# Moving one subtraction in the expert stage and one set of transposes in the attention stage

## The chip, the cores and the metric

The kernel runs on one core of one Trainium2 chip. The time is device microseconds of that core for one execution. TensorE does the matrix products and transposes into PSUM banks, VectorE (DVE) and ScalarE (ACT) read these banks and do elementwise work, GpSimd (POOL) does elementwise work on SBUF alone and issues gathers, SyncE (SP) issues the other transfers. Each engine works through its own queue in order, and queues meet through semaphores only.

## The reference, cut to what matters

32 sequences of 100 tokens, width 512 (3200 rows), with a context of 361 rows for each sequence. Two layers, each a cross attention and a feed-forward part:

- layer 0, attention: a decayed running sum over the projected context, whose mean over time comes to one summary row per sequence; it is added to the normalised rows and normalised again.
- layer 0, feed-forward: a router picks 2 of 16 experts for each row (at most 256 rows an expert); an expert is `(silu(x Wg) * (x Wu)) Wd` with Wg, Wu 512 x 352 and Wd 352 x 512; a shared expert of width 704 runs on all rows.
- layer 1, attention: queries, new keys and new values from the 100 rows; keys and values of the 361 context rows are the context itself; softmax over 461 keys, then the output projection.
- layer 1, feed-forward: gate, up and down products of width 2048, with rows, weights and hidden values rounded in blocks of 32 (a scale for each block, 8-bit floats).

All products are held to float32 accuracy: each operand is split into a high bfloat16 half and a low one (the value less the high half), and three products high x high, high x low, low x high are summed in PSUM.

## The kernel before, in words

Five phases run one after the other: `summary_phase`, `route_phase`, `expert_phase`, `attention_phase`, `mx_phase`. Within a phase each engine has a loop of its own, written out by hand; the order of the calls in it is the order of its queue. The change touches two of them.

**Expert stage** (`expert_phase`, one turn `part(t, k)` for each of 16 experts, on every engine). TensorE multiplies the 256 gathered rows by the gate and up weights of expert t in three pieces of the 352 columns (128, 128, 96; L1280), turns the rows of the next expert (L1246), a tile of the last stage's down weights and a piece of the attention weights (L1255, L1263), and then makes the down product (L1300) from the three pieces of the gated block. The gated block goes piece by piece: ScalarE SiLU (L1140), VectorE product with the up half (L1217), ScalarE high half (L1145), VectorE low half (L1223). Before TensorE may start the next expert's gate product it needs both halves of that expert's gate weights (n = 0) and up weights (n = 1): ScalarE copies the high half (`split`, L1101), VectorE subtracts to get the low half (`split`, L1195), 128 x 1408 elements each. In ScalarE's queue the high half of the next gate weights already stands behind the second piece (m = 1), the high half of the next up weights behind the third piece and the copy of the slots (L1127). In VectorE's queue both low halves stand behind the third piece and the copy of the slots (L1204). VectorE also rounds a tile of the last stage's down weights in three parts between the pieces (`mx_piece`, L93 to L111, L1191), and GpSimd makes the low half of the down weights (L1083, L1084) and the product with the scale (L1090).

**Attention stage** (`attention_phase`, one turn for each batch b of 32; queries and new keys are projected for two batches at a time). TensorE's queue in a turn: attended values of b-1 (`attend`, L1813), scores of b (`score`, L1828), transposes of a 128 x 512 weight tile for the last stage (`turn_tile`, L1861), output projection of b-1 (`output`, L1841), transposes of the probabilities (`turn_prob`, L1852), transposes of the normalised rows of b+2 (`turn_rows`, L1761), new values of b+1 (`new_values`, L1795), and in odd b the projection of the next pair (`project`, L1780, 96 matmuls). The weight tile is rounded by VectorE (L93, L95, L97, L1641, L1647, L1650, L1655) and scaled back by GpSimd (L1495, L1498, which `turn_tile` waits for). Its transposes are evicted by ScalarE (high half, L1559) and VectorE (low half, L1660); `project` waits for that low half, since it writes the same PSUM banks. `output` waits for the high (ScalarE, L1553) and low half (VectorE, L1678) of the attended values, `turn_prob` for the exponentials (ScalarE, L1583), which wait for the maximum (VectorE, L1719, L1722), `turn_rows` for VectorE's normalised rows (L1622). ScalarE's queue in a turn is: attended high half, context values, new values, exponentials, probabilities' high half (L1586, L1587), rows' high half (L1527), tile's high half (L1559); VectorE takes the low halves in the same order (L1731, L1733, L1628, L1660).

Of the kernel before, what the change touches and what calls it, by code (L numbers as in the profile page):

```python
# [21 lines left out]
E, I, CAP = 16, 352, 256  # L22
# [34 lines left out]
def repeat(eng, steps, count, body, unroll=1, head=0, tail=0):  # L57


    start = max(head, unroll)  # L60
    for t in range(start):
        n0 = steps.n
        body(t, t % unroll)
        per = steps.n - n0
    end = start + (count - start - tail) // unroll * unroll
    if end > start:
        n1 = steps.n
        with eng.Fori(start, end - unroll + 1, unroll) as t:
            steps.base = (t - start) * per
            for k in range(unroll):  # L70
                body(t + k if k else t, k)
        steps.base, steps.n = 0, n1 + (end - start) * per
    for t in range(end, count):
        body(t, t % unroll)


def later(t, n):

    return not isinstance(t, int) or t >= n
# [11 lines left out]
def mx_scales(dve, st, src, amax, scale, inv):  # L91

    st.did(dve.tensor_reduce(amax, blocks(src), axis=AX.X, op=ALU.max, apply_absolute_value=True))  # L93
    st.settle()
    st.did(dve.tensor_scalar(scale, amax, 1.0 / FP8_MAX, MX_EPS, ALU.mult, ALU.max))  # L95
    st.settle()
    st.did(dve.reciprocal(inv, scale))  # L97
    st.settle()


def mx_round(dve, st, src, inv, r, m, done=None):


    st.did(dve.tensor_tensor(blocks(r), blocks(src), wide(inv, MXB), ALU.mult))  # L104
    st.settle()
    st.did(dve.tensor_scalar(m.bitcast(U32), r.bitcast(U32), 0x7F800000, 0xFFFFFFFF,  # L106
                             ALU.bitwise_and, ALU.bitwise_and))
    st.settle()
    st.did(dve.tensor_scalar(m, m, 2.0 ** -6, 1.5 * 2.0 ** 20, ALU.max, ALU.mult))  # L109
    st.settle()  # L110
    ins = dve.tensor_tensor(r, r, m, ALU.add)  # L111
    if done is None:
        st.did(ins)
        st.settle()
    else:
        ins.then_inc(done, 1)
# [281 lines left out]
def last_of(t, count):  # L398
    return isinstance(t, int) and t == count - 1
# [558 lines left out]
def expert_phase(nc, g, w_gate, w_up, w_down, down2, squares, slots_d, eout_d, down_d):  # L958
# [5 lines left out]
    with ExitStack() as es:  # L964
# [40 lines left out]
        with nc.Block() as block:  # L1005
# [159 lines left out]
            @block.vector  # L1165
            def _(dve):
                st = Steps(dve, dve_c)

                def mx_low(t, k):
                    dve.wait_ge(wT_hi, t + 1)  # L1170
                    lo, hi = (dnT[k][:, h, :, :].rearrange("p c i -> p (c i)") for h in (LO, HI))
                    dve.tensor_tensor(lo, bank[6][:, :], hi, ALU.subtract).then_inc(wT_lo, 1)

                def squares_low(t):
                    dve.wait_ge(sq_hi, t + 1)
                    lo, hi = (wT[:, h, :, :, bass.ds(t * 32, 32)].rearrange("p c n i -> p (c n) i")
                              for h in (LO, HI))
                    dve.tensor_tensor(lo, bank[7][:, :].rearrange("p (a i) -> p a i", i=32), hi,
                                      ALU.subtract).then_inc(sq_lo, 1)

                def mx_piece(t, k, n):

                    if n == 0:
                        dve.wait_ge(wst_in, t * 16 + 16)
                        if later(t, 1):
                            dve.wait_ge(dq_done, t)
                        mx_scales(dve, st, wstage[:, :], wamax[:, :], wscale[:, :], winv[:, :])
                    if n == 1:
                        mx_round(dve, st, wstage[:, :], winv[:, :], wr[:, :], wm[:, :])
                    if n == 2:  # L1190
                        dve.tensor_tensor(wr[:, :], wr[:, :], wm[:, :], ALU.subtract).then_inc(round_done, 1)  # L1191

                def split(t, k, n):
                    dve.wait_ge(gu_hi, 2 * t + n + 1)
                    dve.tensor_tensor(gu[k][:, LO, n, :, :].rearrange("p c i -> p (c i)"),  # L1195
                                      gu_raw[k][:, n, :, :].rearrange("p c i -> p (c i)"),
                                      gu[k][:, HI, n, :, :].rearrange("p c i -> p (c i)"),
                                      ALU.subtract).then_inc(gu_lo, 1)

                def slots_of(t, k):  # L1200
                    dve.wait_ge(xs_ps, 2 * t + 2)
                    if later(t, 2):
                        dve.wait_ge(gu_ps, 3 * t - 3)
                    dve.tensor_copy(xsT[k][:, :, :, P:CAP].rearrange("p h c q -> p (h c) q"),  # L1204
                                    bank[3][:, :].bitcast(BF16).rearrange("p (c q) -> p c q", q=P)
                                    ).then_inc(xsT_done_v, 1)
                for n in range(2):
                    split(0, 0, n)
                slots_of(0, 0)

                def part(t, k):
                    for m, (_, rows) in enumerate(IC):
                        dve.wait_ge(silu_done, 3 * t + m + 1)
                        if later(t, 1) or m >= 2:
                            dve.wait_ge(hT_hi, 3 * t + m - 1)
                            dve.wait_ge(hT_lo, 3 * t + m - 1)
                        dve.tensor_tensor(h[(k + m) % 2][0:rows, :], act_g[(k + m) % 2][0:rows, :],  # L1217
                                          bank[(k + m) % 2][0:rows, CAP:2 * CAP], ALU.mult).then_inc(h_done, 1)
                        mx_piece(t, k, m)
                        dve.wait_ge(hT_hi, 3 * t + m + 1)  # L1220
                        if later(t, 1):
                            dve.wait_ge(out_ps, 2 * t)
                        dve.tensor_tensor(hT[0:rows, LO, m, :], h[(k + m) % 2][0:rows, :], hT[0:rows, HI, m, :],  # L1223
                                          ALU.subtract).then_inc(hT_lo, 1)
                    if not last_of(t, E):
                        slots_of(t + 1, 1 - k)
                        for n in range(2):
                            split(t + 1, 1 - k, n)
                    if later(t, 1):
                        mx_low(t - 1, 1 - k)  # L1230
                        squares_low(t - 1)
                    dve.wait_ge(round_done, t + 1)
                repeat(dve, st, E, part, unroll=2, tail=2)
                mx_low(E - 1, 1)
                squares_low(E - 1)
# [74 lines left out]
def attention_phase(nc, g, ctx, gate2, up2, xs_d, pick_d, eout_d, x3_d):  # L1310
# [15 lines left out]
    with ExitStack() as es:  # L1326
# [51 lines left out]
        with nc.Block() as block:  # L1378
# [376 lines left out]
            def _(pe):  # L1755
                def turn_rows(n):
                    pe.wait_ge(xn_done, n + 1)
                    if n >= 1:
                        pe.wait_ge(xg_lo, n)
                    for c in range(DC):  # L1760
                        ins = pe.transpose(bank[6][:, c * S:(c + 1) * S], xn[:, c * P:(c + 1) * P],  # L1761
                                           ident[0:S, 0:S])
                    ins.then_inc(x_ps, 1)
# [92 lines left out]
                def turn_tile(n):  # L1856
                    pe.wait_ge(w_dq, n + 1)
                    if n >= 2:
                        pe.wait_ge(w_lo, n - 1)
                    for c in range(DC):  # L1860
                        ins = pe.transpose(bank[4 + n % 2][:, c * P:(c + 1) * P], wq_[n % 2][:, c * P:(c + 1) * P],  # L1861
                                           ident[:, :])
                    ins.then_inc(w_ps, 1)
# [5 lines left out]
                for b in range(B):  # L1869
                    t, i = b // NB, b % NB  # L1870
                    if b >= 1:
                        attend(b - 1)
                    if i == 0:
                        pe.wait_ge(qk_lo, t * 8 + 8)
                    score(b)
                    turn_tile(b)
                    if b >= 1:
                        output(b - 1)
                    turn_prob(b)
                    if b + NB < B:  # L1880
                        turn_rows(b + NB)
                    if i == 0:
                        new_values(b + 1)
                    elif b + 1 < B:
                        new_values(b + 1)
                        project(t + 1)
# [308 lines left out]
```

## Time and profile before

| | us |
|---|---|
| median of 3 runs | 2251.08 (2250.08 to 2251.82) |
| the profiled execution | 2247.67 |
| its span | 2245.8 |
| TensorE matmuls busy | 1933.5 (86%) |
| VectorE busy | 1514.7 (67%) |
| ScalarE busy | 582.7 (26%) |
| GpSimd busy | 830.2 (37%) |
| granted TensorE clock, mean | 0.941 of full speed |

Times in rows are microseconds from the start of the span. The granted clock (PEclk) of a stretch is a mean of two levels, 2.4 GHz (1.00) and 1.2 GHz (0.50). The expert stage runs from about 566 to 810 us, the attention stage from about 825 to 1430 us. An idle time in square brackets in a row is that of the engine in front of the instruction, with the releaser that ended it. `xN` is a count of merged instructions. Some instructions start before the one in front of them on the same engine has ended in the records.

### The profile page before, as it was taken

The page shows a single profiled execution, that of the slowest core. Times are in us where ns is not written, and L with a number is a line of the kernel's source. Part 1 is how long each engine was busy: PE and PEld are TensorE (multiplying, and loading weights), DVE is VectorE, ACT ScalarE, POOL GpSimd, SP SyncE. Part 2 cuts the span into 40 slices and gives each one's busy share as a digit, 9 for nine tenths or more (in the row PEclk, how much of TensorE's full clock was granted, in tenths as well). Part 3 has the DMA queues.
Part 4 walks back from the last instruction along what each step waited for, and adds up shares of the span by engine and source line. Part 5 has one row for each costly group of instructions (what it writes and reads, how often), then busy time and mean ns, then how long its engine had stood idle before and what let it go on. Part 6 is the DMA issues. An engine that isn't in the chain of part 4 may idle for free. (4 is left out here: it accounts for less than half of the span.)

```text
span 2245.8 us, 36387 instructions
## 1 busy us (share of the span) xinstructions
PE 1933.5 (86%) x12995; PEld 1174.0 (52%) x13071; DVE 1514.7 (67%) x2603; ACT 582.7 (26%) x1149; POOL 830.2 (37%) x665
## 2 busy tenths in 40 slices
PE   3528989998799938888888888599999999999998
PEld 1215456455677726676777767344444444444443
DVE  1176667752688856877777777377777777777774
ACT  0121222121566623333333333111111111111110
POOL 0154333430232344545555554133333333333332
PEclk8858999999899978999999999899999999999999
DMA  9662412220888865656565654233323233332322
GB/s 320 202 225 93 141 64 102 77 72 24 283 276 271 253 169 130 156 130 149 137 160 122 155 133 89 77 85 71 70 65 75 61 70 69 71 65 61 70 62 51
DMA packets 360950, 278.29 MB, mean 124 GB/s; under 512 B 249414, under 2 KB 278086, under 8 KB 360592
## 3 DMA queue, kind: packets, MB, share of 16 engines
q1 hardware_dynamic: 350704, 255.40, 42.6%
q0 software_dynamic: 10144, 21.53, 3.3%
q8 instruction: 65, 1.06, 0.2%
q14 instruction: 37, 0.30, 0.0%
HBM read 164.32 MB, written 60.34 MB: 100 GB/s over the span
## 5 line engine op out<-in xcount | busy, mean ns | idle before, releaser
L2138 PE MATMUL bank<-gateT,xqT 128*128 128x512 bf16 x1150 | 268.8, 383 | 25.6 <-DMA xqT<-mxb 20.9
L2138 PE MATMUL bank<-upT,xqT 128*128 128x512 bf16 x1200 | 275.4, 379 | 0.0
L2152 PE MATMUL bank<-downT,mhT 128*128 128x512 bf16 x1200 | 269.5, 382 | 6.6 <-DMA mhT<-hb 6.6
L2138 PEld LDWEIGHTS bank<-gateT,xqT 128*128 128x128 bf16 x1200 | 118.1, 99 | 167.7 <-DMA xqT<-mxb 20.9
L2019 POOL TENSOR_TENSOR hq<-hr,hscale 128x1024 f32<-128x1024 f32 x50 | 95.6, 1911 | 292.8 <-DVE hr L2100 292.8
L2152 PEld LDWEIGHTS bank<-downT,mhT 128*128 128x128 bf16 x1200 | 117.9, 98 | 150.3 <-DMA mhT<-hb 7.1
L2138 PEld LDWEIGHTS bank<-upT,xqT 128*128 128x128 bf16 x1200 | 117.5, 98 | 141.9 <-issue 0.6
L2090 DVE TENSOR_TENSOR hraw<-mact,bank 128x512 f32<-128x512 f32 x100 | 68.4, 684 | 129.5 <-ACT mact L2053 129.5
L2053 ACT ACTIVATE mact<-bank 128x512 f32<-128x512 f32 x100 | 59.3, 593 | 325.0 <-PE bank L2138 325.0
L1280 PE MATMUL bank<-xsT,gu 128*128 128x256 bf16 (+1 forms) x1152 | 130.5, 275 | 14.9 <-DVE gu L1195 14.0
L1780 PE MATMUL bank<-xgT,wT 128*128 128x200 bf16 x1536 | 135.9, 251 | 1.6 <-DVE xgT L1628 1.3
L1780 PEld LDWEIGHTS bank<-xgT,wT 128*128 128x128 bf16 x1536 | 132.6, 98 | 7.8 <-issue 5.1
L1280 PEld LDWEIGHTS bank<-xsT,gu 128*128 128x128 bf16 (+1 forms) x1152 | 117.0, 107 | 32.0 <-issue 21.3
L1477 POOL TENSOR_TENSOR V<-arow,V 128x512 bf16<-128x512 f32 (+1 forms) x96 | 127.8, 1356 | 13.1 <-ACT V L1547 13.1
L2022 POOL TENSOR_TENSOR hb<-hq,hb 128x1024 bf16<-128x1024 f32 x50 | 106.5, 2130 | 64.8 <-ACT hb L2049 64.8
L877 PE MATMUL bank<-xT,gs 128*128 128x384 bf16 (+3 forms) x720 | 114.8, 312 | 9.8 <-DVE hs L705 8.8
L877 PE MATMUL bank<-xT,us 128*128 128x384 bf16 (+3 forms) x720 | 112.2, 308 | 0.0
L1841 PE MATMUL bank<-wT,oT 128*100 128x512 bf16 x384 | 110.3, 449 | 1.2 <-ACT oT L1553 1.2
L893 PE MATMUL bank<-ds_,hsT 128*128 128x512 bf16 (+1 forms) x440 | 103.1, 385 | 1.5 <-issue 0.6
L393 POOL TENSOR_SCALAR arstd<-amv 100x1 f32<-100x1 f32 x32 | 15.1, 473 | 234.4 <-DVE amv L1614 234.4
L2049 ACT ACTIVATE hb<-hq 128x1024 bf16<-128x1024 f32 x50 | 52.7, 1055 | 180.8 <-POOL hq L2019 180.8
L877 PEld LDWEIGHTS bank<-xT,gs 128*128 128x128 bf16 (+1 forms) x720 | 71.6, 103 | 48.2 <-issue 15.1
(246 smaller groups left out, 3586.1 us busy)
## 6 DMA issues: line engine op xcount, KB each, us to landing
crow<-in_ctx SPq DMA_DIRECT2D x32, 512.0 KB, 7.1
arow<-in_ctx SPq DMA_DIRECT2D x32, 512.0 KB, 5.4
gu_raw<-in_L_ffn_w_gate SPq DMA_DIRECT2D x16, 704.0 KB
gu_raw<-in_L_ffn_w_up SPq DMA_DIRECT2D x16, 704.0 KB
slots_d<-zeros SPq DMA_DIRECT2D x4, 2048.0 KB, 13.7
xs<-slots_d SPq DMA_DIRECT2D x16, 512.0 KB, 4.7
down_raw<-in_L_ffn_w_down SPq DMA_DIRECT2D x16, 512.0 KB
eout_d<-eo SPq DMA_DIRECT2D x32, 256.0 KB, 2.1
```

The costliest lines, as they stand in the source:

```text
L877: ins = pe.matmul(bank[2 * (q % 2) + v][0:rows_, 0:tn * P].rearrange("r (t q) -> r t q", q=P), w_[:, w, c, i0:i0 + rows_], xT[:, t0:t0 + t ...
L893: ins = pe.matmul(bank[4 + j % 3][:, :], hT[0:rows_, a, c, j * P:(j + 1) * P], ds_[0:rows_, w, c, :], start=n == 0, stop=n == 17)
L1280: ins = pe.matmul(bank[(k + m) % 2][0:rows, u * CAP:(u + 1) * CAP], gu[k][:, w, u, c, i0:i0 + rows], xsT[k][:, a, c, :], start=n == 0, sto ...
L1477: pool.tensor_tensor(v[0:rows, r, LO, :], rows_of[0:rows, r, :], v[0:rows, r, HI, :], ALU.subtract).then_inc(v_lo, 1)
L1780: ins = pe.matmul(bank[4 + q % 4][:, 0:NB * S], wT[:, h, c, w, (q % DC) * P:(q % DC + 1) * P], xgT[u][:, a, c, :], start=n == 0, stop=n == 11)
L1841: ins = pe.matmul(bank[3][0:S, :], oT[:, a, c, :], wT[:, h, c, WO, :], start=n == 0, stop=n == 11)
L2019: pool.tensor_tensor(blocks(hq[j][:, :]), blocks(hr[:, :]), wide(hscale[:, :], MXB), ALU.mult).then_inc(hdq_done, 1)
L2022: pool.tensor_tensor(hb[j][:, LO, :], hq[j][:, :], hb[j][:, HI, :], ALU.subtract).then_inc(hq_lo, 1)
L2053: act.activation(act_g[v][:, :], bank[v][:, :], ACT.Silu).then_inc(silu_done, 1)
L2090: dve.tensor_tensor(hraw[:, v * D:(v + 1) * D], act_g[v][:, :], bank[2 + v][:, :], ALU.mult).then_inc(h_done, 1)
L2138: ins = pe.matmul(bank[2 * u + v][:, :], xqT[k][:, a, c, :], w[:, h, c, i0:i0 + D], start=n == 0, stop=n == 11)
L2152: ins = pe.matmul(bank[6 + k][:, :].rearrange("p (r q) -> p r q", r=4), hT[j][:, a, c, :], downT[:, h, 2 * j + c // 4:16:4, c % 4, :], sta ...
```

## The change

Two edits. In the expert stage VectorE's low half of the next gate weights is taken behind the second piece of the gated block, and only that of the up weights stays behind the copy of the slots. In the attention stage TensorE's transposes of the weight tile move from behind the scores to behind the transposes of the rows, in front of the new values.

```diff
@@ expert_phase, VectorE, part(t, k) @@
                         dve.tensor_tensor(hT[0:rows, LO, m, :], h[(k + m) % 2][0:rows, :], hT[0:rows, HI, m, :],
                                           ALU.subtract).then_inc(hT_lo, 1)
+                        if m == 1 and not last_of(t, E):
+                            split(t + 1, 1 - k, 0)
                     if not last_of(t, E):
                         slots_of(t + 1, 1 - k)
-                        for n in range(2):
-                            split(t + 1, 1 - k, n)
+                        split(t + 1, 1 - k, 1)
@@ attention_phase, TensorE, loop over b @@
                     score(b)
-                    turn_tile(b)
                     if b >= 1:
                         output(b - 1)
                     turn_prob(b)
                     if b + NB < B:
                         turn_rows(b + NB)
+                    turn_tile(b)
                     if i == 0:
                         new_values(b + 1)
```

## Rows read from the trace of the kernel before

**Rows 1.** Windows of the expert stage: stretch, its length, busy time by engine, PEclk.
```profile
572.10:793.35 221.25, 205.74 (x1687) 161.16 (x1702) 175.27 (x282) 137.95 (x222) 66.02 (x45) 0.99 0.84 266
588.59:793.35 204.76, 190.93 (x1582) 150.27 (x1596) 165.22 (x265) 128.87 (x209) 61.63 (x42) 1.00 0.83 262
676.48:690.90 14.42, 13.64 (x113) 10.76 (x115) 11.56 (x20) 8.94 (x15) 4.41 (x3) 1.00 0.83 277
```

**Rows 2.** Waits, both stages: who waited for whom, us, times, longest.
```profile
PE bank L1861 <- POOL awq L1498: 64.3, 29, 2.5
...
PE bank L1280 <- DVE gu L1195: 14.0, 15, 1.3
```

**Rows 3.** Timeline, one expert turn: start, us, engine, line, what.
```profile
674.64 1.61 DVE L1195 TENSOR_TENSOR gu<-gu_raw,gu 128x1408 bf16<-128x1408 f32 x1
...
676.17 0.68 DVE L1172 TENSOR_TENSOR dnT<-bank,dnT 128x512 bf16<-128x512 f32 x1
...
676.49 8.03 PE L1280 MATMUL bank<-xsT,gu 128*128 128x256 bf16 x72 [1.13 <-DVE gu L1195]
...
683.13 1.36 ACT L1101 ACTIVATE gu<-gu_raw 128x1408 bf16<-128x1408 f32 x1
...
685.40 0.41 DVE L1217 TENSOR_TENSOR h<-act_g,bank 96x256 f32<-96x256 f32 x1
...
686.34 3.84 PE L1300 MATMUL bank<-dn,hT 128*128 128x512 bf16 x17
...
687.07 1.36 ACT L1101 ACTIVATE gu<-gu_raw 128x1408 bf16<-128x1408 f32 x1
687.27 3.40 DVE L1195 TENSOR_TENSOR gu<-gu_raw,gu 128x1408 bf16<-128x1408 f32 x2
```

**Rows 4.** Windows of attention: pairs at full clock, with a fall; batches 2 to 29.
```profile
928.24:963.57 35.33, 30.57 (x317) 25.04 (x314) 28.71 (x55) 12.14 (x30) 19.15 (x18) 1.00 0.61 147
963.57:1000.19 36.62, 32.26 (x316) 25.83 (x314) 28.70 (x55) 12.14 (x30) 19.12 (x18) 0.95 0.62 142
...
891.57:1403.73 512.16, 449.53 (x4372) 360.25 (x4370) 401.68 (x757) 170.00 (x420) 263.97 (x249) 0.96 0.59 136
```

**Rows 5.** Timeline, start of the expert stage: ScalarE's high half, VectorE's low half.
```profile
566.07 1.38 ACT L1101 ACTIVATE gu<-gu_raw 128x1408 bf16<-128x1408 f32 x1 [30.93 <-DMA gu_raw<-in_L_ffn_w_gate]
...
567.48 1.62 DVE L1195 TENSOR_TENSOR gu<-gu_raw,gu 128x1408 bf16<-128x1408 f32 x1 [13.03 <-ACT gu L1101]
```

**Rows 6.** Timeline of batch 4 (even, full clock; starts at 928.24), VectorE and TensorE.
```profile
932.43 0.57 DVE L1678 TENSOR_TENSOR oT<-bank,oT 128x400 bf16<-128x400 f32 x1
...
935.19 1.04 DVE L1622 TENSOR_SCALAR axn<-xrow,amv,arstd 100x512 f32<-100x512 f32 x1
...
938.02 0.37 DVE L1731 TENSOR_TENSOR pT<-bank,pT 128x200 bf16<-128x200 f32 x1
...
933.32 0.66 PE L1861 MATMUL bank<-ident,awq 128*128 128x128 f32 x4 [2.48 <-POOL awq L1498]
933.81 2.75 PE L1841 MATMUL bank<-wT,oT 128*100 128x512 bf16 x12
936.40 0.52 PE L1852 MATMUL bank<-ident,prob 100*128 100x100 f32 x4
...
937.11 2.75 PE L1795 MATMUL bank<-wT,xgT 128*100 128x512 bf16 x12
```

**Rows 7.** Timeline of batch 5 (odd): tile's low half, projection's start.
```profile
952.40 0.68 DVE L1660 TENSOR_TENSOR upT<-bank,upT 128x512 bf16<-128x512 f32 x1
...
953.23 1.02 PE L1780 MATMUL bank<-xgT,wT 128*128 128x200 bf16 x10
```

**Rows 8.** Timeline of batch 6 (even, starts at 963.57), with a fall of the clock.
```profile
973.42 0.52 PE L1852 MATMUL bank<-ident,prob 100*128 100x100 f32 x4
...
974.65 0.37 DVE L1731 TENSOR_TENSOR pT<-bank,pT 128x200 bf16<-128x200 f32 x1 [1.33 <-ACT pT L1587]
```

**Rows 9.** Timeline of batch 7 (odd), behind a batch with a fall.
```profile
983.28 0.66 PE L1861 MATMUL bank<-ident,awq 128*128 128x128 f32 x4 [1.85 <-POOL awq L1498]
```

## The prediction

> **What bounds the kernel now.** The page's first table has TensorE busy for most of the span and VectorE for two thirds; which of them sets the time differs by stage, so the two stages that the diff touches are read one by one: windows first, then the waits, then the timeline of one turn of each loop.
>
> *Expert stage.* From the first gate matmul of expert 0 to that of expert 15 pass 221.25 us, 15 turns. All but the first take 204.76, 14.63 on average, and the one that I read closely 14.42 [rows 1]; the turns go by a shorter and a longer kind. TensorE waits once per turn, for VectorE's low half of the gate/up weights: 14.0 us over 15 times [rows 2]. The timeline of a turn [rows 3] shows the loop. TensorE starts at 676.49. VectorE's third product (L1217) follows at 685.40, 8.91 us later. Both low halves (L1195) come last in VectorE's queue, 3.40 us for the two, and end at 690.67; 0.23 us later TensorE starts again. VectorE has no idle time between its first product and the end of the low halves, so this loop is VectorE's work, and TensorE's wait is what is left over.
>
> *Attention.* TensorE waits 64.3 us over 29 batches for GpSimd's dequantized weight tile (L1861 for L1498) [rows 2]. That looks like the prize, 2.2 us a batch. But two batches take 35.33 us at a granted clock of 1.00, 36.62 with one fall of the clock [rows 4]: 14 pairs (batches 2 to 29) take 512.16, that is 14 x 35.33 = 494.6 and 17.5 for falls. Ten of these pairs' even batches and three of their odd ones hold a fall, read from one window per batch. In the batch at full clock, VectorE works without a gap from the end of the projection to the next one.
>
> **The change, part 1: the low half taken earlier.** Nothing is added or removed; one L1195 moves in front of VectorE's third product. VectorE's own work until the last low half is the same, so there is nothing to win from the order alone. What is new is a detour over ScalarE. The high half of the up weights (L1101, 687.07) runs behind ScalarE's copy of that third product and its copy of the slots, 1.67 us after the product starts [rows 3]. Today it is long under way when VectorE gets to it, because the gate's low half lies in between. Step by step, for one turn:
> - third product 8.91 us after TensorE's start, as now (that start is held by the second piece's SiLU and by VectorE's queue);
> - the moved low half in front of it: 674.64 to the next instruction at 676.17, 1.53 us [rows 3]. Its own input (high half of the gate weights, L1101 at 683.13, ends 684.49) is there before 685.40, so no wait;
> - the up weights' high half starts 1.67 us after the product; VectorE's low half follows a start on ScalarE by 1.41 us where it waits for it (566.07 to 567.48) [rows 5];
> - that low half 1.61 us, then 0.24 us to TensorE (674.64 + 1.61 = 676.25 to 676.49) [rows 3].
> Sum: 8.91 + 1.53 + 1.67 + 1.41 + 1.61 + 0.24 = 15.37 us a turn, 0.96 over this turn's 14.41. The longer kind has VectorE held up early in the turn until GpSimd's subtraction of the down weights ends; in the changed order ScalarE's copies in front of that come earlier relative to TensorE's start, so I let both kinds end at 15.37. Fourteen turns at 15.37 are 215.2; the first takes its time now plus 0.96, and the whole window now is 221.25 with the first turn 16.49 of it: 215.2 + 17.45 - 221.25 = **+11.4 us**. If the longer kind keeps what it has over this turn (14 x 0.21), +14.3; if the wait for ScalarE were a third shorter than I read, +7. The third product, the third piece's copies and so the last down matmuls come 1.5 us later. TensorE starts the eighteen down matmuls at 686.34 and needs 3.84 us; the last third, which reads the third piece, comes about 2.5 us in, at 688.9, or 3.5 us behind the product's start. Product, copy and low half need about 1.4 us (three instructions of 0.4 us with their hand-overs), and 2.0 are left, so nothing is added there. Behind the new wait in VectorE's queue stand two PSUM evictions for other tiles, which nobody waits for within 1 us. SyncE's loads go out behind the same signals, later with the turn. TensorE's wait grows to 1.7 us a turn, 2.8 in the first, where I put 0.8 us for one fall of the clock: **+12** in all.
>
> **Part 2: the tile's transposes.** They move from in front of the output projection to behind the row transposes; the count and the queues of the others stay. In a batch at full clock [rows 6]: TensorE has stood idle for 2.48 us when the tile comes at 933.32. Without it the output projection starts when VectorE's low half of the attended rows is there (932.43 + 0.57 = 933.00), about 933.08 against 933.81 (the tile's 0.49 behind 933.32), 0.73 earlier; the transposes of the probabilities move from 936.40 to 935.67. The row transposes then wait for the normalised rows (935.19 + 1.04 = 936.23), 936.29 or so; the two sets of transposes take 0.35 and 0.49, and the new values start at 937.13 against 937.11. So **at full clock nothing is won**: the wait for GpSimd turns into a wait for VectorE. The projection of an odd batch starts 0.15 us behind VectorE's low half of the weight tile (952.40 + 0.68 = 953.08 to 953.23) [rows 7], and VectorE's queue is unchanged.
>
> What changes is the price of a fall. Today one in an even batch moves the probabilities' transposes from 8.16 to 9.85 us after the batch's start, 1.69 late (973.42 against 936.40), and VectorE's low half of them from 9.78 to 11.08, 1.30 late: 0.39 us of slack, 1.3 us paid [rows 6, 8]. Now they start 0.73 earlier, slack 1.12, so a fall costs 1.69 - 1.12 = 0.57. And the idle stretch in front shrinks, from 2.48 to 2.24 in an even batch; in an odd one behind a slow one it is 1.85 now [rows 9] and 1.6 then. Falls stand today in 10 of 14 even batches and 3 of 14 odd ones; I take 8 and 0. 8 x 0.57 = 4.6 instead of 17.5, and about 1 us more in batch 1, which holds one now: **-14 us**. Bounds: -18.5 with no fall left, 0 with the falls and their price as they are, above zero where the falls spread.
>
> The Trainium skill (TensorE: Matmul & The Clock Gate, Part 4: PE-mode transpose) says that transposes don't count as work to the clock gate in the way matmuls do. By that the four tile transposes belonged to the idle stretch, which would shrink by 0.7 us and not by 0.24, with fewer falls left than I take: some 2 us more gain, an estimate. The same page (Why this matters for your kernels) speaks against part 2: drops are to be avoided by keeping idle gaps under some 3 us. By it neither the present gaps of 2.5 us nor the new ones cause falls, part 2 wins nothing, and the sum is +12. The trace has 1.2 GHz behind idle stretches of 2.48 us [rows 8], so it disagrees.
>
> **Sum.** +12 - 14 = -2 us. The profiled execution took 2247.67 us, span 2245.8; the median of the three is 2251.08, and the difference is applied to that: **2249 us**. My error in each part is some 3 us.
>
> **Rivals.**
> 1. *The falls stay.* The clock goes on falling behind 2.2 us of idle as often as now, and the slack is eaten by ScalarE, whose copies of probabilities, rows and tile now come in a bunch. Price: part 2 is 0 to -3, so +9 to +12, 2260 to 2263, slower. It decides from the point where more than about 10 of 28 batches pay over 1.2 us. For it: 2.24 is near 2.48. Against: odd batches fall rarely. A second way here is that the falls have another cause than the idle stretch and simply stay, part 2 at 0, 2263: 0.03 of the chance, since the one shown stands behind 2.48 us of idle. The 3 us rule of the Trainium skill's page on TensorE would speak for that way.
> 2. *The clock falls in the expert stage.* TensorE's wait grows to 1.7 us in every turn, near the 1.85 that gave falls in 3 of 10 odd batches; a fall costs up to 1.5 us there. Four to eight falls: +6 to +12 more, 2255 to 2261. Against: the fall comes behind a wait in no turn now.
> 3. *No detour.* If ScalarE's high half of the up weights were ready in time, part 1 would be 0 or give back the 0.2 us by which the two low halves together are longer today than twice one of them (3.40 against 2 x 1.61) [rows 3]: up to -3. With part 2: 2234 to 2237. Against: the order in ScalarE's queue is unchanged and the signal it needs comes 1.5 us later.
>
> **Chances.** Forecast case 0.57 (2244 to 2255 by itself), rival 1 0.18, rival 2 0.13, rival 3 0.12. About 0.2%, 4.5 us, is what can be told from no change. The forecast case gives faster 0.18, same 0.35, slower 0.04; rivals 1 and 2 slower 0.27 and same 0.04; rival 3 faster 0.12. So faster 0.30, same 0.39, slower 0.31. Range 2240 to 2262: it leaves out most of rival 3 and the top of rival 1.
>
> **What would show it.** Right: turns of 15.4 us in the expert stage and TensorE waiting about 1.7 us for L1195 in each; VectorE idle about 1.1 us in front of the up weights' low half; pairs of batches at 35.3 to 36 us; the output projection waiting for the attended rows (L1678), no wait of L1861 for GpSimd. Wrong in part 1: turns of 14.4 to 14.9. Wrong in part 2: pairs of 36.6 us and more as often as now, or full-clock pairs under 35.3.

## The result and the profile after

The changed kernel takes 2271.1 us, median of 8 runs (2250.13 to 2280.02), against 2251.26 us (2248.56 to 2255.43) before: the ratio is 1.008, 95% interval 1.0049 to 1.0111, slower by 20 us. I had forecast 2249 with a range to 2262. The profiled execution took 2270.06 us, span 2268.1, mean granted clock 0.934. The spread is new as well: the eight runs lie 30 us apart where those of the kernel before lie 7 apart. The run of 2250.13 has a granted clock of 0.942, the one of 2276.64 has 0.930.

The windows of the two stages, of the kernel after (stretch, length, busy time of TensorE, weight loads, VectorE, ScalarE, GpSimd, granted clock, DMA share, GB/s), answering [rows 1] and [rows 4]:

```profile
574.07:823.50 249.43, 222.54 (x1687) 169.76 (x1703) 164.97 (x282) 137.62 (x224) 65.95 (x45) 0.92 0.74 236
659.69:676.74 17.05, 15.30 (x113) 11.62 (x114) 11.09 (x20) 9.23 (x17) 4.39 (x3) 0.90 0.77 238
744.93:760.31 15.38, 13.64 (x113) 10.75 (x114) 11.23 (x20) 9.23 (x17) 4.40 (x3) 1.00 0.80 257
928.10:1426.44 498.34, 441.77 (x4372) 355.36 (x4370) 401.77 (x757) 173.43 (x420) 264.08 (x249) 0.98 0.61 140
999.42:1035.35 35.93, 32.39 (x316) 25.71 (x314) 28.69 (x55) 12.30 (x30) 19.13 (x18) 0.95 0.65 145
1035.35:1070.69 35.34, 30.92 (x316) 25.10 (x314) 28.72 (x55) 12.45 (x30) 19.15 (x18) 1.00 0.61 147
```

The first line is the fifteen expert turns: 249.43 us against 221.25, 28.2 more, where I had put 12. The second and third are two of these turns. One takes 15.38 us at full clock, which is the 15.37 of the forecast; the other takes 17.05 at a granted clock of 0.90, and ten of the fifteen turns are of this kind (an eleventh fall stands behind them, in the last expert's own turn). The sum for this window is 11.4 us, as forecast without falls, and 10 x 1.67 = 16.7, together 28.1. The fourth line is attention's batches 2 to 29: 498.34 us against 512.16, 13.8 less, where I had put 13 for these batches. The last two are a pair of batches with a fall of the clock, 35.93 (36.62 before), and one without, 35.34 (35.33).

The timeline of the kernel after over an expert turn with a fall (start, us, engine, line, what, idle time before it and its releaser; lines behind the inserted ones have numbers one higher than in the kernel before, so the gate and up product is L1281 here):

```profile
659.70 9.70 PE L1281 MATMUL bank<-xsT,gu 128*128 128x256 bf16 x72 [1.69 <-DVE gu L1195]
...
664.85 0.42 DVE L1217 TENSOR_TENSOR h<-act_g,bank 128x256 f32<-128x256 f32 x1 [4.19 <-ACT act_g L1140]
...
670.28 1.62 DVE L1195 TENSOR_TENSOR gu<-gu_raw,gu 128x1408 bf16<-128x1408 f32 x1
...
671.82 0.41 DVE L1217 TENSOR_TENSOR h<-act_g,bank 96x256 f32<-96x256 f32 x1
...
673.49 1.36 ACT L1101 ACTIVATE gu<-gu_raw 128x1408 bf16<-128x1408 f32 x1
674.88 1.63 DVE L1195 TENSOR_TENSOR gu<-gu_raw,gu 128x1408 bf16<-128x1408 f32 x1 [1.12 <-ACT gu L1101]
...
676.75 0.50 PE L1281 MATMUL bank<-xsT,gu 128*128 128x256 bf16 x3 [1.69 <-DVE gu L1195]
```

and over a turn without one:

```profile
744.94 8.03 PE L1281 MATMUL bank<-xsT,gu 128*128 128x256 bf16 x72 [1.69 <-DVE gu L1195]
...
748.42 0.42 DVE L1217 TENSOR_TENSOR h<-act_g,bank 128x256 f32<-128x256 f32 x1 [2.52 <-ACT act_g L1140]
```

These are to be held against [rows 3]. VectorE now stands idle for 1.12 us in front of the low half of the up weights, until ScalarE's high half: the new wait, where the steps had it. TensorE's idle stretch at the end of the turn is 1.69 us (2.00 in the first turn), against 0.73 in the short turns and 1.13 to 1.16 in the long ones before. Behind it the gate and up product takes 9.70 us in the one turn and 8.03 in the other: 1.67 us lost at 1.2 GHz. It is lost at the head of the chain that sets the turn, since VectorE's first product comes 5.15 us behind TensorE's start (664.85) and not 3.48 (748.42), and all that follows is late by the same 1.67.

Attention, the kernel after, an even batch with a fall and its neighbour without, answering [rows 6] and [rows 8]:

```profile
1003.62 0.57 DVE L1679 TENSOR_TENSOR oT<-bank,oT 128x400 bf16<-128x400 f32 x1
1004.29 4.45 PE L1842 MATMUL bank<-wT,oT 128*100 128x512 bf16 x12 [2.27 <-issue]
...
1008.58 0.52 PE L1853 MATMUL bank<-ident,prob 100*128 100x100 f32 x4
...
1009.80 0.37 DVE L1732 TENSOR_TENSOR pT<-bank,pT 128x200 bf16<-128x200 f32 x1 [0.65 <-ACT pT L1588]
```

```profile
1040.23 2.76 PE L1842 MATMUL bank<-wT,oT 128*100 128x512 bf16 x12 [2.27 <-issue]
...
1042.83 0.52 PE L1853 MATMUL bank<-ident,prob 100*128 100x100 f32 x4
...
1044.24 2.75 PE L1796 MATMUL bank<-wT,xgT 128*100 128x512 bf16 x12
1045.15 0.37 DVE L1732 TENSOR_TENSOR pT<-bank,pT 128x200 bf16<-128x200 f32 x1
```

The output projection starts as soon as the attended rows' low half is there (the profile files the wait under "issue"). A fall still makes that product 1.7 us longer (4.45 against 2.76), but VectorE waits only 0.65 us for it where it waited 1.33 [rows 8].

An idle stretch of the odd batch in front of these two, longer than the 1.69 us of the expert stage and without a fall behind it:

```profile
982.29 2.76 PE L1842 MATMUL bank<-wT,oT 128*100 128x512 bf16 x12 [2.02 <-issue]
```

Eight odd batches of this execution have such a stretch of 1.99 to 2.03 us in front of the output projection, and in all eight the product takes 2.76 us, at full clock. So the length of the stretch alone doesn't say where a fall comes.

Spans differ by 22.3 us, and the two windows give 28.2 - 13.8 = 14.4. Of the rest, 6.5 lie between the first transfer of the attention stage and its first scores. Windows of that start, of the kernel after and of the kernel before:

```profile
845.49:896.50 51.01, 15.27 (x116) 13.21 (x117) 18.61 (x35) 7.21 (x17) 22.47 (x25) 0.57 0.59 136
```

```profile
813.99:858.48 44.49, 13.92 (x116) 12.11 (x117) 18.64 (x35) 7.21 (x17) 22.23 (x25) 0.60 0.68 156
```

In the profiles of the nine experiments below this stretch is 48.1 to 49.9 us, whatever they change (49.2 with part 1 alone, 49.6 with part 2 alone), so the 44.49 of before was a short one and the 51.01 of after a long one, and the difference isn't put down to the change. It can also be why that profiled execution (2247.67) lay under the median. The last 1.4 us are small differences elsewhere, the eleventh fall among them.

### The profile page after: what moved, and what is told of

Its sections match the earlier page's. It is cut to its first block and busy times, and to the rows that moved or that the text cites. A ratio compares the mean times of both kernels' runs of the same rounds, so it can differ in the third digit from the quotient of the medians.

```text
span 2268.1 us, 36387 instructions
## 1 busy us (share of the span) xinstructions
PE 1943.4 (86%) x12995; PEld 1177.8 (52%) x13071; DVE 1503.4 (66%) x2603; ACT 585.1 (26%) x1149; POOL 830.4 (37%) x665
## 5 line engine op out<-in xcount | busy, mean ns | idle before, releaser
L1281 PE MATMUL bank<-xsT,gu 128*128 128x256 bf16 (+1 forms) x1152 | 148.8, 298 | 26.5 <-DVE gu L1195 25.7
L1281 PEld LDWEIGHTS bank<-xsT,gu 128*128 128x128 bf16 (+1 forms) x1152 | 126.2, 115 | 52.7 <-issue 32.9
L1842 PE MATMUL bank<-wT,oT 128*100 128x512 bf16 x384 | 98.2, 410 | 56.4 <-issue 55.2
L1478 POOL TENSOR_TENSOR V<-arow,V 128x512 bf16<-128x512 f32 (+1 forms) x96 | 127.5, 1353 | 14.8 <-ACT V L1548 14.8
L1842 PEld LDWEIGHTS bank<-wT,oT 128*100 128x100 bf16 x384 | 49.0, 134 | 93.4 <-issue 66.6
L393 POOL TENSOR_SCALAR arstd<-amv 100x1 f32<-100x1 f32 x32 | 15.3, 479 | 223.3 <-DVE amv L1615 223.3
## 6 DMA issues: line engine op xcount, KB each, us to landing
slots_d<-zeros SPq DMA_DIRECT2D x4, 2048.0 KB, 13.8
```

Of the source, the lines that this page charges most:

```text
L1281: ins = pe.matmul(bank[(k + m) % 2][0:rows, u * CAP:(u + 1) * CAP], gu[k][:, w, u, c, i0:i0 + rows], xsT[k][:, a, c, :], start=n == 0, sto ...
L1478: pool.tensor_tensor(v[0:rows, r, LO, :], rows_of[0:rows, r, :], v[0:rows, r, HI, :], ALU.subtract).then_inc(v_lo, 1)
L1842: ins = pe.matmul(bank[3][0:S, :], oT[:, a, c, :], wT[:, h, c, WO, :], start=n == 0, stop=n == 11)
```

## Experiments

**Theory.** Two things happened, and they are independent. Part 1 costs 0.96 us a turn through ScalarE, and the idle stretch of 1.69 us that comes with it lets TensorE's clock fall behind it, 1.67 us more in most turns. Part 2 saves 14 us since falls in attention got fewer and cheaper. **Rivals:** the falls in the expert stage have another cause, the transposes' move among them; the shorter attention is chance; the moved instruction itself is late, whatever ScalarE does.

### The two parts alone

The first kernel keeps only this edit, the second (further down) only the other:

```diff
+                        if m == 1 and not last_of(t, E):
+                            split(t + 1, 1 - k, 0)
                     if not last_of(t, E):
                         slots_of(t + 1, 1 - k)
-                        for n in range(2):
-                            split(t + 1, 1 - k, n)
+                        split(t + 1, 1 - k, 1)
```

> Only the moved low half of the expert stage, attention as before. Theory A (the detour over ScalarE lengthens a turn to 15.4 us, and TensorE's longer wait lets its clock fall in most turns, 1.67 us more each): the time is some 2277 us with a spread of 20 us between executions, turns of 15.4 and 17.05 us mixed, the window from the first to the sixteenth gate product 233 to 250 us, attention's batches 2 to 29 near 512 us as before. Rival B (the falls in the expert stage come from something else in the changed kernel, the transposes' move among them): turns of 15.4 only, 2263 us, with the spread of the kernel before, 7 us.

Measured: 2286.95 us, median of 6 (2263.95 to 2290.87), ratio 1.0136 (1.0102 to 1.017). Windows of the expert stage and of attention's batches 2 to 29, of the kernel with the low half alone:

```profile
571.48:827.62 256.14, 229.18 (x1687) 173.02 (x1703) 164.19 (x282) 137.67 (x224) 65.98 (x45) 0.90 0.72 230
931.95:1445.60 513.65, 451.21 (x4373) 360.50 (x4371) 401.85 (x757) 170.28 (x420) 264.21 (x249) 0.95 0.58 136
```

All fourteen turns behind the first take 17.04 to 17.08 us: every one holds a fall, and 256.14 us are 34.9 more than before (11.4 and 14 x 1.67 = 23.4 make 34.8). Attention is as it was. So the falls don't need part 2, and the time is 10 us worse than the 2277 I expected here. One of the six executions took 2263.95 us at a granted clock of 0.939, where the other five have 0.927 or 0.928. That is the 2263 expected for turns without falls; no profile of it was taken.

```diff
                     score(b)
-                    turn_tile(b)
...
                     if b + NB < B:
                         turn_rows(b + NB)
+                    turn_tile(b)
```

> Only the moved transposes of attention, the expert stage as before. Theory A (a fall of the clock in an even batch costs 0.6 us where it cost 1.3, and odd batches no longer fall): batches 2 to 29 take 498 us against 512, time 2237 us, spread as before. Rival B (the change lengthens the start of attention, 51.0 us from its first transfer to its first scores in the changed kernel against 44.5 before): 2243 us. Rival C (the shorter attention was luck of one execution): 2251 us.

Measured: 2237.1 us, median of 6 (2234.98 to 2239.67), ratio 0.9933 (0.992 to 0.9947). The same two windows, of the kernel with the transposes alone:

```profile
572.34:793.40 221.06, 205.49 (x1687) 161.06 (x1702) 175.31 (x282) 138.16 (x222) 66.05 (x45) 0.99 0.81 265
895.21:1394.26 499.05, 443.25 (x4373) 355.98 (x4370) 401.99 (x757) 173.51 (x420) 264.37 (x249) 0.98 0.60 140
```

As theory A had it, to the microsecond in the time: 15 us faster than the 2252.43 of the kernel before measured beside it, the expert stage untouched, attention 13 us shorter. The parts add up: +34.5 and -15.3 against the medians of the kernel before beside them make +19.2, and the whole change has +19.8.

### The idle stretch filled

The changed kernel, and in front of TensorE's wait for the gate and up weights six matmuls whose result nobody reads (spare matmuls):

```diff
                     pe.wait_ge(xsT_done_v, t + 1)
+                    for _ in range(6):
+                        pe.matmul(bank[2][:, :], identb[:, :],
+                                  xsT[k][:, HI, 0:2, :].rearrange("p c s -> p (c s)"), start=True, stop=True)
                     pe.wait_ge(gu_hi, 2 * t + 2)
```

> The changed kernel with six spare matmuls of 512 columns (their result is not used) in TensorE's wait at the end of each expert turn. Theory A (the idle wait is what lets the clock fall): no fall in the expert stage, all turns 15.4 us, the window 233 us against 249, time 2237 + 12 = 2249 us, and the spread back at some 5 us. Rival B (the falls have another cause, or the chip counts the spare products differently): turns of 17.05 us stay, 2265 to 2270 us.

Measured: 2248.18 us, median of 12 (2245.6 to 2254.13), ratio 0.9985 (0.9974 to 0.9995). The expert window of the changed kernel filled, and its waits there (who waited for whom, us in total, times, longest; L1284 is the gate and up product in this kernel):

```profile
573.31:805.56 232.25, 224.76 (x1779) 169.82 (x1792) 165.83 (x282) 135.90 (x221) 65.34 (x45) 0.99 0.78 250
```

```profile
DVE gu L1195 <- ACT gu L1101: 17.1, 16, 1.1
...
PE bank L1284 <- DVE gu L1195: 5.2, 12, 0.6
```

No turn holds a fall, they take 15.2 to 15.5 us behind the first, and the spread is back at 8.5 us. VectorE's wait for ScalarE is untouched (1.1 us a turn) and TensorE starts its product just as late; only its idle time is nearly gone (0.3 to 0.6 us a turn). So it is the idle stretch that costs the 23 us between 2271.1 and 2248.2. Against the kernel with the transposes alone the remainder is 2248.18 - 2237.1 = 11.1 us: part 1 without falls, where the sum had 11.4.

Two in place of six:

```diff
-                    for _ in range(6):
+                    for _ in range(2):
```

> The changed kernel with two spare matmuls in place of six at the end of each expert turn: TensorE's idle stretch there is some 1.2 us, as in the longer turns of the kernel before, none of which fell. Theory A (what counts is the length of the idle stretch, and 1.2 us are short enough): turns of 15.4 us, no fall, time 2248 us. Rival B (the stretch must be nearly gone, or any such stretch falls in turns this long): falls in part of the turns, 2252 to 2265 us.

Measured: 2249.17 us, median of 12 (2243.45 to 2252.72), ratio 0.9988 (0.9976 to 1.0001). Window and wait of the changed kernel with two spare matmuls:

```profile
578.32:810.13 231.81, 211.93 (x1718) 164.08 (x1732) 166.39 (x282) 136.99 (x223) 66.00 (x45) 0.99 0.78 251
```

```profile
PE bank L1284 <- DVE gu L1195: 15.0, 12, 1.3
```

The remaining idle stretches are 1.1 to 1.4 us, and no turn has a fall behind one; behind 1.69 us it was 11 turns of 15. That agrees with the 1.13 to 1.16 of the longer turns before. The last kernel below reaches 1.52 us, also without a fall.

### ScalarE's order

The changed kernel, and ScalarE takes both high halves behind the second piece:

```diff
                         if m == 1 and not last_of(t, E):
-                            split(t + 1, 1 - k, 0)
+                            for n in range(2):
+                                split(t + 1, 1 - k, n)
                     if not last_of(t, E):
                         slots_of(t + 1, 1 - k)
-                        split(t + 1, 1 - k, 1)
```

> The changed kernel, and in ScalarE's queue the high half of the up weights too stands behind the second piece, ahead of the third piece and the copy of the slots. Theory A (the extra 0.96 us of a turn is VectorE's wait for that high half, behind ScalarE's copies): no wait, turns of 14.4 to 14.9 us as before, no fall of the clock in the expert stage, window 221 us, time 2237 us as with the transposes alone. Rival B (the moved low half itself delays what TensorE needs, whatever ScalarE does): turns stay above 15 us, time over 2248 us.

Measured: 2236.52 us, median of 6 (2233.21 to 2237.19), ratio 0.9931 (0.9913 to 0.9949). Window and timeline of the kernel with ScalarE's copies earlier:

```profile
573.77:795.18 221.41, 206.60 (x1687) 160.79 (x1703) 175.41 (x282) 137.17 (x222) 66.01 (x45) 0.99 0.83 266
```

```profile
688.81 0.41 DVE L1217 TENSOR_TENSOR h<-act_g,bank 96x256 f32<-96x256 f32 x1
...
690.68 1.87 DVE L1195 TENSOR_TENSOR gu<-gu_raw,gu 128x1408 bf16<-128x1408 f32 x1
...
692.78 1.48 PE L1281 MATMUL bank<-xsT,gu 128*128 128x256 bf16 x12 [0.82 <-DVE gu L1195]
```

The low half of the up weights no longer waits, and turns are back at 14.4 to 14.8 us. The moved instruction costs nothing; the wait behind it did. It gains nothing either: the time is that of the transposes alone (2237.1), as the step "nothing to win from the order alone" said.

### Attention filled

The kernel before, with nine spare matmuls while TensorE waits for the weight tile (and the wait for the bank in front of them):

```diff
                 def turn_tile(n):
-                    pe.wait_ge(w_dq, n + 1)
                     if n >= 2:
                         pe.wait_ge(w_lo, n - 1)
+                    for _ in range(9):
+                        pe.matmul(bank[4 + n % 2][:, :], identb[:, :], wT[:, HI, 0, WQ, :], start=True, stop=True)
+                    pe.wait_ge(w_dq, n + 1)
```

> The kernel before with nine spare matmuls of 512 columns (their result is not used) in TensorE's wait for the weight tile in attention. Theory A: no batch under a granted clock of 1.00, all pairs of batches 35.3 us, batches 2 to 29 495 us against 512, time 2232 us. Rival B (the falls don't hang on the idle stretch, or cost nothing that VectorE does not cover): 2248 to 2251 us.

Measured: 2236.65 us, median of 6 (2233.57 to 2240.21), ratio 0.9928 (0.9914 to 0.9943). Batches 2 to 29 of the kernel before, filled:

```profile
897.95:1392.91 494.96, 481.02 (x4596) 371.26 (x4622) 402.05 (x757) 170.25 (x420) 264.44 (x249) 1.00 0.59 141
```

The clock stays at 1.00 and the batches take 494.96 us, my 14 x 35.33 = 494.6. The time is 4.7 us above what I expected. In the last two batches TensorE had no wait for the tile, and there the spare matmuls stand in the way: from the scores of batch 30 to the last output projection 25.3 us pass, against 21.5 in the kernel before. From batch 30 to the end it is 845.4 us (2238.3 less 1392.91) against 840.6 in the next kernel.

That one has the expert stage as before, the transposes moved and the spare matmuls in front of the output projection, but for the last ones (the added wait is that for the bank which they write):

```diff
                 def output(b):
+                    if b >= 1:
+                        pe.wait_ge(x3_done, b)
+                    for _ in range(9 if b + 2 < B - 1 else 0):
+                        pe.matmul(bank[3][:, :], identb[:, :], wT[:, HI, 0, WQ, :], start=True, stop=True)
                     pe.wait_ge(oT_hi, b + 1)
```

> The expert stage as before, attention's transposes moved, and nine spare matmuls of 512 columns (result not used) in TensorE's wait ahead of the output projection, except at the last batches. Theory A (what is left of falls there, 6 to 8 at 0.6 us, goes with the idle stretch): pairs of 35.3 us only, batches 2 to 29 495 us, time 2237 - 4 = 2233 us. Rival B: the spare matmuls run into the work behind them and cost what they save: 2237 us or more.

Measured: 2231.84 us, median of 6 (2228.34 to 2235.8), ratio 0.9912 (0.9893 to 0.9932). Batches 2 to 29:

```profile
895.80:1390.60 494.80, 485.91 (x4596) 372.36 (x4622) 401.83 (x757) 174.57 (x420) 264.17 (x249) 1.00 0.60 141
```

It beats both kernels: 19 us under before, 39 under the change. The falls that part 2 leaves cost about 4 us (499.05 to 494.80), and with the stretch filled none is left in these batches.

### Two attempts on VectorE's queue in the expert stage

The first stands on the kernel just shown, the second on the first. VectorE's product with the up half is L1218 here, its low half of a piece L1225, TensorE's gate and up product L1282.

```diff
                 def part(t, k):
+                    mx_piece(t, k, 0)
                     for m, (_, rows) in enumerate(IC):
...
-                        mx_piece(t, k, m)
+                        if m:
+                            mx_piece(t, k, m)
```

> As the one before, and in the expert stage VectorE takes the scales of the rounded tile (three small instructions, 1.2 us with their hand-overs) in front of the first product of a turn, where it stands idle for some 2.3 us, not behind it. Theory A (the expert turn is VectorE's queue between its first product and the last low half): turns shorter by 0.7 to 1.2 us, to 13.4 to 13.8, where TensorE's own work begins to bound them; window 205 to 210 us against 221, time 2233 - 13 = 2220 us. Rival B (turns are bound elsewhere, or GpSimd's work on the down weights holds the moved instructions up past the first product): window 221 us or longer, 2233 us or more.

Measured: 2231.78 us, median of 6 (2226.35 to 2235.27), ratio 0.9909 (0.9889 to 0.9928): no change. Expert window and timeline of the kernel with the scales ahead:

```profile
577.20:795.93 218.73, 205.54 (x1687) 161.01 (x1702) 175.68 (x282) 138.37 (x222) 67.25 (x45) 0.99 0.84 267
```

```profile
694.92 8.03 PE L1282 MATMUL bank<-xsT,gu 128*128 128x256 bf16 x72 [0.73 <-DVE gu L1195]
...
698.40 0.42 DVE L1218 TENSOR_TENSOR h<-act_g,bank 128x256 f32<-128x256 f32 x1 [1.20 <-ACT act_g L1140]
699.33 1.15 POOL L1084 TENSOR_TENSOR dn<-down_raw,dn 96x512 bf16<-96x512 f32 x1
699.48 1.28 DVE L1225 TENSOR_TENSOR hT<-h,hT 128x256 bf16<-128x256 f32 x1 [0.66 <-ACT hT L1145]
700.37 0.38 ACT L1140 ACTIVATE act_g<-bank 128x256 f32<-128x256 f32 x1 [1.01 <-PE bank L1282]
700.78 0.42 DVE L1218 TENSOR_TENSOR h<-act_g,bank 128x256 f32<-128x256 f32 x1
```

Theory A fell. The long turns are nearly gone (twelve of fifteen are 14.42 to 14.46 now), but no turn is under that. The window is 2.5 us shorter than in the kernel that it stands on, which doesn't show in the medians. The second product still starts 5.86 us behind TensorE (700.78 less 694.92), as before. VectorE has idle time in front of the first piece's low half now, 0.66 us, and the second piece's SiLU ends at 700.75, so it holds the second product. I had taken "VectorE has no gap" for "VectorE sets the pace", while up to this product its queue and the SiLU run level.

```diff
-                        if m:
-                            mx_piece(t, k, m)
+                        if m < 2:
+                            mx_piece(t, k, m + 1)
```

> As the kernel with the scales ahead, and the other two parts of VectorE's rounding one place earlier as well: the rounding behind the first product, the last subtraction behind the second. Theory A (with the scales ahead the turn is held by the second piece's SiLU, 5.86 us behind TensorE's start, and by VectorE's queue from there; with the rounding in front of it the third piece's SiLU comes to hold it, 8.5 us behind the start in place of 8.9): turns of 14.0 us, window 213 us, time 2226 us. Rival B (the rounding meets GpSimd's subtractions of the down weights, which hold it up, and pushes the second product back): turns of 14.4 us or more, 2232 us or more.

Measured: 2242.11 us, median of 6 (2238.54 to 2246.84), ratio 0.9962 (0.9949 to 0.9976), 10 us slower than the kernel it stands on. VectorE's timeline with the rounding ahead, and GpSimd's subtraction beside it:

```profile
697.71 0.42 DVE L1218 TENSOR_TENSOR h<-act_g,bank 128x256 f32<-128x256 f32 x1 [1.43 <-ACT act_g L1140]
...
698.05 1.69 POOL L1084 TENSOR_TENSOR dn<-down_raw,dn 96x512 bf16<-96x512 f32 x1
...
698.76 1.26 DVE L106 TENSOR_SCALAR em<-er 128x512 uint32<-128x512 uint32 x1
...
701.68 0.41 DVE L1218 TENSOR_TENSOR h<-act_g,bank 128x256 f32<-128x256 f32 x1
...
704.12 0.42 DVE L1218 TENSOR_TENSOR h<-act_g,bank 96x256 f32<-96x256 f32 x1 [1.08 <-ACT act_g L1140]
```

Rival B holds: the second product comes 3.97 us behind the first (701.68 less 697.71) and not 2.38. Of these 1.6 us, L106 beside GpSimd makes 0.8 (1.26 us against 0.43 in the kernel with the scales ahead); the rest is the rounding's own time. The third product then waits for its SiLU. Turns take 14.8 to 15.2 us behind the first, and TensorE's idle stretch at their end is 1.07 to 1.52 us. A turn with the longest:

```profile
679.22 8.03 PE L1282 MATMUL bank<-xsT,gu 128*128 128x256 bf16 x72 [1.52 <-DVE gu L1195]
```

All fifteen products behind these stretches take 8.02 or 8.03 us, so none holds a fall.

## Why the prediction was wrong

- *Part 1, the turn at full clock:* 15.37 us by the sum, 15.38 measured; without falls 11.1 us in all against 11.4. VectorE waits 1.12 us in front of the up weights' low half, as said. That both kinds of turn end alike was right too. "If the longer kind keeps what it has" didn't come.
- *Part 1, the clock:* **this is the step that failed.** The sum has "TensorE's wait grows to 1.7 us a turn, 2.8 in the first, where I put 0.8 us for one fall of the clock". The wait of a turn was right (1.69 us; 2.00 in the first, where the sum had 2.8), the number of falls was not: eleven of the fifteen stretches were followed by a fall in the profiled execution, all fifteen in the one with part 1 alone. At 1.67 us each these are 18 and 25 us, where the sum had 0.8. The case stood there as rival 2, with 0.13 and "four to eight falls", "up to 1.5 us". It should have had the largest chance. I sized it by the share of odd batches that fell behind 1.85 us (3 of 10) and by the count before, where no stretch was over 1.25. Neither says anything of a stage in which the same stretch recurs every turn with the gate product right behind it, and length alone was a poor guide: the changed kernel's odd batches have 2.0 us eight times without a fall. The price was too low as well: a fall here is paid whole, for the slowed product is the head of the chain.
- *Part 2, nothing won at full clock:* pairs of 35.34 against 35.33. Right.
- *Part 2, the price of a fall:* 0.57 by the sum, 35.93 - 35.34 = 0.59 measured. The count was 6 of 14 pairs in the profiled execution where I had taken 8; no odd batch fell, as I had taken it. -13.8 us for batches 2 to 29 against -12.9, and 15.3 us for the part alone against 14.
- *Rival 1* (the falls stay in attention) and *rival 3* (no detour) did not come. By the rule of the Trainium skill (TensorE: Matmul & The Clock Gate, Why this matters for your kernels), idle gaps under some 3 us, neither stage would have falls. The traces disagree in both: falls behind 2.27 us in attention and behind 1.69 in the expert stage, none there when the stretch is filled.
- *The range* ended at 2262 although rival 2 with a fall in every turn, 14 x 1.67 = 23 us, was to be worked out from the same rows. A case that repeats with the loop can come in every turn, as in part 1 alone, and I had priced it as a few.

What stays open is which turns fall. Of eight executions of the changed kernel one took 2250.13 us and one 2280.02, with the same instructions, at granted clocks of 0.942 and 0.931; the profiled one has falls in nine turns in a row behind the first, and then in one of the other five. Why 1.69 us is followed by a fall here and 2.0 us in the odd batches of attention isn't is open too. No experiment here controls either.

## What to carry to other kernels

A wait on TensorE has two prices, its length and what the clock does behind it, and the second can be the larger: before an instruction is moved, work out the idle stretch that TensorE has then, and ask whether it recurs every turn in front of the product that heads the chain. A few spare matmuls in the stretch show in one run which of the prices one is paying, and they can stay: here they gave 23 us back in the changed kernel and some 15 us in the kernel before. They belong only where TensorE would wait: in the last two batches of the filled kernel before they cost 4 us. When one of two queues is reordered, follow the other: VectorE's low half moved for nothing as long as ScalarE's high half, its input, stayed where it was.

## What the runs showed of the hardware

- In the expert stage an idle stretch of 1.69 us on TensorE (2.00 in the first turn) was followed by 1.2 GHz 11 times of 15, with part 1 alone 15 times of 15; one of 1.1 to 1.4 us never (two spare matmuls; its twelve executions lie within 9.3 us), and one of 1.07 to 1.52 us never (the last kernel, 15 stretches).
- In attention 2.48 us gave 10 falls in 14 even batches 1.85 us 3 in 10 odd ones and 2.25 us none in 4 odd ones before; 2.27 us gave 6 in 14 even batches and 2.0 us none in 8 odd ones after.
- Executions of the changed kernel differ by 30 us, at granted clocks of 0.930 to 0.942, while those of the same kernel with the stretch filled keep within 8.5. Only one of the eight was profiled, so the falls of the others aren't counted.
- VectorE's low half of the first piece (two inputs in SBUF) took 1.28 us in the kernel with the scales ahead, where GpSimd's L1084 ran beside it, and 0.42 in the kernel before at 682.01, where GpSimd's L1084 had ended at 681.65. L1195 took 1.87 us beside GpSimd's L1090 and 1.62 us alone. The Trainium skill (SBUF — State Buffer, SBUF: two separate sides) says that a VectorE operation with two SBUF inputs and a GpSimd operation that reads SBUF exclude each other on a shared pair of ports; the trace agrees. The 1.28 us cost nothing in that turn, since they ended at 700.76 and the SiLU that the second product needs at 700.75.
